# Decoder layer on one core: the last group of 512 tokens handled in two pairs of tiles, with the expert list built behind its ranks

### What does this kernel compute?

```python
x = x + ssd_block(layernorm(x))                  # scan, y * silu(z), RMS norm, @ out_proj
x = x + xattn(layernorm(x), ctx_1024)            # softmax(x ctx^T) ctx
xf = layernorm(x)
scores = softmax(xf @ gate_w.T)
_, idx = top_k(scores + gate_b, 6)
pos = rank of each (token, expert) pair within its expert
xb = zeros((E, 128, D)).at[expert, pos].set(xf[tok], mode='drop')
yb = (silu(xb @ w1.T) * (xb @ w3.T)) @ w2.T      # per expert
y = zeros_like(xf).at[tok].add(yb[...] * weight)
z = silu(xf @ ws1.T) * (xf @ ws3.T) @ ws2.T      # shared expert
return x + y + z
```

### Which lines change?

The first three groups keep their order. For the last one, a function `finale` on each engine takes the place of scan and tail:

- its tiles go in two pairs, early (0, 1) and late (2, 3), each with its own roots, attention, router, ranks and slots; the pairs alternate in each engine's program, and transposes of the early pair go to banks DD instead of B;
- the gate of this group is done on VectorE, and the state behind its last tile isn't made;
- GpSimd issues the scatters of the group before from the beginning of the scan on, between its other work, and those of the last group as the pairs' slots come;
- the list of experts is made right behind the ranks of the late pair, between the parts of the shared expert; SyncE stores the last group's output behind the first loads of weights.

The scatters around the roots of the first three groups stand where they stood.

```diff
+        def turned(g, t):
+            return (DD if g == LAST and t < 2 else B)[t % 2]
@@ SyncE
             for q in range(RING):
                 first.append(number_of(sp, slice(LIST + q, LIST + q + 1), EXPERTS))
                 load_expert(q, first[q])
+            store_out(LAST)
             for b in range(2):
                 sp.wait_ge(sent[b].sem, sent[b].of(GROUPS // 2 - 1))
@@ GpSimd
-            scatter(GROUPS - 1, range(TOP * TILES))
+            def finale(g):
+                early, late = PAIRS
+                scatter(g - 1, range(0, 2))
+                decayed_input(g, 0)
+                decayed_state(g, 0)
+                decayed_input(g, 1)
+                scatter(g - 1, range(2, 3))
+                decayed_state(g, 1)
+                decayed_input(g, 2)
+                scatter(g - 1, range(3, 4))
+                decayed_state(g, 2)
+                scatter(g - 1, range(4, 12))
+                gate_root(g, early)
+                scatter(g - 1, range(12, 14))
+                x1_root(g, early)
+                scatter(g - 1, range(14, 17))
+                gate_root(g, late, 2)
+                scatter(g - 1, range(17, 19))
+                x1_root(g, late, 2)
+                x2_root(g, early)
+                scatter(g - 1, range(19, TOP * TILES))
+                scatter(g, range(0, 1))
+                x2_root(g, late, 2)
+                scatter(g, range(1, TOP * TILES))
@@ ScalarE
+            def finale(g):
+                early, late = PAIRS
+                scan(g)
+                out_side(g, None, early)
+                rows_to_score(g, early)
+                out_side(g, None, late)
+                softmax(g, early)
+                probs_over(g, early)
+                rows_to_score(g, late)
+                route_in(g, early)
+                route_exp(g, early)
+                softmax(g, late)
+                probs_over(g, late)
+                route_in(g, late)
+                route_exp(g, late)
+                for n in range(len(SB)):
+                    shared_act(g, n)
@@ VectorE
+            def gate(g, t):
+                dve.wait_ge(s_ysum.sem, s_ysum.of(g, t + 1))
+                dve.wait_ge(s_z.sem, s_z.of(g, t + 1))
+                dve.tensor_tensor(yg[:, t, :], yg[:, t, :], zs[:, t, :], ALU.mult).then_inc(s_yg.sem, 1)
+            def finale(g):
+                early, late = PAIRS
+                scan_start(g)
+                for t in (0, 1, 2):
+                    masked_decay(g, t)
+                    next_state(g, t)
+                    scale_inter(g, t)
+                    if t:
+                        add_inter(g, t - 1)
+                        gate(g, t - 1)
+                    if t == 1:
+                        layer_out(g - 1, early)
+                scale_inter(g, 3)
+                masked_decay(g, 3)
+                add_inter(g, 2)
+                gate(g, 2)
+                block_out(g, early)
+                add_inter(g, 3)
+                gate(g, 3)
+                attention_rows(g, early)
+                layer_out(g - 1, late)
+                attention_max(g, early)
+                attention_sums(g, early)
+                block_out(g, late, 2)
+                attention_out(g, early)
+                attention_rows(g, late, 2)
+                router_rows(g, early)
+                choose_max(g, early)
+                attention_max(g, late)
+                choose(g, early)
+                attention_sums(g, late)
+                place(g, early)
+                attention_out(g, late)
+                router_rows(g, late, 2)
+                choose_max(g, late)
+                choose(g, late)
+                place(g, late)
+                first_counts()
+                shared_mult(g, 0)
+                active_list()
+                shared_mult(g, 1)
+                shared_mult(g, 2)
+                layer_out(g, ALL)
@@ TensorE
+            def finale(g):
+                early, late = PAIRS
+                rows(g, 0)
+                for t in (0, 1, 2):
+                    inter(g, t)
+                    if t == 0:
+                        rows(g, 1)
+                    new_state(g, t)
+                    skip(g, t)
+                    if t + 2 < TILES:
+                        rows(g, t + 2)
+                    if t == 1:
+                        shared_out(g - 1, early)
+                    heads_out(g, t)
+                inter(g, 3)
+                turn_yg(g, 0)
+                turn_yg(g, 1)
+                skip(g, 3)
+                project_out(g, 0)
+                project_out(g, 1)
+                heads_out(g, 3)
+                shared_out(g - 1, late)
+                turn_xl(g, 0)
+                turn_xl(g, 1)
+                turn_yg(g, 2)
+                turn_yg(g, 3)
+                attention_score(g, 0)
+                attention_score(g, 1)
+                project_out(g, 2)
+                turn_probs(g, early)
+                project_out(g, 3)
+                attend(g, early)
+                turn_xl(g, 2)
+                turn_xl(g, 3)
+                turn_xf(g, early)
+                attention_score(g, 2)
+                logits(g, early)
+                attention_score(g, 3)
+                turn_probs(g, late)
+                attend(g, late)
+                ranks(g, early)
+                turn_xf(g, late)
+                logits(g, late)
+                shared_in(g, 0)
+                ranks(g, late)
+                ...
```

More of the change, by code:

```diff
@@ L405, in rank, with rounds, pair_end @@
             return C[t // 2][:, D + t % 2 * EXPERTS:D + (t % 2 + 1) * EXPERTS]
-        def rounds(front, scan, tail_and_front):
+        ALL, PAIRS = range(TILES), (range(0, 2), range(2, 4))
+        def rounds(front, scan, tail_and_front, finale):
             front(0)
-            for g in range(GROUPS):
+            for g in range(LAST):
                 scan(g)
-                tail_and_front(g, g + 1 if g + 1 < GROUPS else None)
+                tail_and_front(g, g + 1)
+            finale(LAST)
+        def turned(g, t):
+            return (DD if g == LAST and t < 2 else B)[t % 2]
+        def pair_end(t):
+            return t // 2 * 2 + 2
         class Step:
@@ L550, in tail_and_front @@
                         fill_sum(4 * t, 4 * t + 4)
[L551 to L556, removed]
+                move_c(f)
+            def finale(g):
+                scan(g)
+            rounds(front, scan, tail_and_front, finale)
             sp.wait_ge(s_elist.sem, s_elist.of(0))
@@ L605, in _, with inverse_root @@
             pool.wait_ge(s_half.sem, s_half.of(0))
[L607 to L611, removed]
+            def inverse_root(slot, src, scale, count, var, done, tiles=ALL):
+                cut = slice(tiles[0], tiles[-1] + 1)
+                pool.tensor_scalar(var_eps[:, slot, cut], src[:, cut], scale, EPS, ALU.mult, ALU.add).then_inc(var.sem, 1)
+                pool.wait_ge(var.sem, count)
+                pool.tensor_tensor(rstd[:, slot, cut], var_eps[:, slot, cut], minus_half[:, cut], ALU.pow).then_inc(done.sem, 1)
             def front_root(g):
@@ L655, in scatter, with decayed_input @@
                         oob_is_err=False).then_inc(sent[b].sem, 16)
-            def scan(g):
[L658 to L673, removed]
+            def decayed_input(g, t):
+                if t == 0:
+                    pool.wait_ge(s_ecum.sem, s_ecum.of(g))
+                pool.wait_ge(s_xdt.sem, s_xdt.of(g, t + 1))
+                if g and t == 0:
+                    pool.wait_ge(m_state.sem, m_state.of(g - 1))
+                pool.tensor_tensor(per_head(xdec[:, t, :]), per_head(xdt[:, t, :]),
+                                   heads(e_end[:, t, :]), ALU.mult).then_inc(s_xdec.sem, 1)
@@ L681, in scan, with gate_root, x1_root @@
                     if t:
-                        gate(t - 1)
+                        gate(g, t - 1)
                     if g == 0 and t == 0:
                         front_root(1)
-                gate(TILES - 1)
+                gate(g, TILES - 1)
+            def gate_root(g, tiles=ALL, k=1):
+                pool.wait_ge(s_sumsq.sem, s_sumsq.of(g, tiles[-1] + 1))
+                inverse_root(2, sumsq[:], 1.0 / INNER, v_yg.of(g, k), v_yg, r_yg, tiles)
+            def x1_root(g, tiles=ALL, k=1):
+                pool.wait_ge(x1_mv.sem, x1_mv.of(g, tiles[-1] + 1))
+                inverse_root(3, mv[:, 2, :, 1], 1.0, v_x1.of(g, k), v_x1, r_x1, tiles)
@@ L697, in tail_and_front @@
-                inverse_root(3, mv[:, 2, :, 1], 1.0, g, t_var, t_rstd, 2)
-                behind = BEFORE_GATE_ROOT + (BEFORE_LAST_ROOT if last else BEFORE_FRONT_ROOT)
+                gate_root(g)
+                x1_root(g)
+                behind = BEFORE_GATE_ROOT + (BEFORE_FRONT_ROOT if g + 2 < GROUPS else BEFORE_LAST_ROOT)
                 scatter(g - 1, range(BEFORE_GATE_ROOT, behind))
@@ L833, in scan, with out_side @@
```

(222 more changed lines are left out.)

443 lines of the change are left out of this document (184 added, 259 removed).

### What did one profiled run look like?

One profiled execution on the slowest core, in us unless ns is written; L12 is line 12 of the kernel. 1 busy time (PEld: TensorE's weight loads), 2 busy tenths in 40 slices (PEclk: granted clock), 3 DMA queues, 4 the chain that ended last, 5 costly groups with the idle time before them and its releaser, 6 DMA issues.

```text
span 512.9 us, 8108 instructions
## 1 busy us (share of the span) xinstructions
PE 413.0 (81%) x2163; PEld 287.3 (56%) x2163; DVE 274.8 (54%) x929; ACT 213.9 (42%) x579; POOL 226.4 (44%) x238
## 2 busy tenths in 40 slices
PE   1987899899999899899989899965980099999900
PEld 1345667554677665577755458854640087777600
DVE  3578626679844668874475796434521034444500
ACT  2469235474943557482545576122300022322200
POOL 3002631310544467463453744567767424545540
PEclk9999769899799989979998989995696589999965
DMA  8402630690001142100100010100006758899425
GB/s 260 137 6 71 206 128 26 202 264 19 6 1 63 43 153 72 25 1 1 43 1 2 5 24 1 41 3 3 2 3 176 249 150 263 249 267 268 83 43 123
DMA packets 37077, 47.24 MB, mean 92 GB/s; under 512 B 10184, under 2 KB 31989, under 8 KB 36561
## 3 DMA queue, kind: packets, MB, share of 16 engines
q1 hardware_dynamic: 28416, 42.38, 26.5%
q0 software_dynamic: 8624, 4.43, 5.0%
HBM read 29.07 MB, written 36.16 MB: 127 GB/s over the span
## 4 chain that ended last, share of the span: by engine, by line
PE 38%; DVE 17%; issue 12%; DMA 12%; POOL 11%; ACT 6%; POOLq 1%; DVEq 0%; SPq 0%; ACTq 0%
DMA out<-zs,tab_s 10%; PE bank L1423 6%; PE bank L1410 5%; PE bank L1532 4%; POOL expert_rows L652 4%; PE bank L1383 3%; PE bank L1523 2%; PE bank L1661 2%; PE bank L1558 2%; POOL rstd L611 2%; DVE stats L957 2%; PE bank L1598 2%; PE bank L1612 2%; PE bank L1728 1%; DVE x L1165 1%
## 5 line engine op out<-in xcount | busy, mean ns | idle before, releaser
L652 POOL DMA_INDIRECT expert_rows<-xf,slot_i x96 | 98.5, 1026 | 30.1 <-issue 27.7
L664 POOL TENSOR_TENSOR xdec<-xdt,e_end 128x512 f32<-128x512 f32 x16 | 22.8, 1423 | 72.9 <-issue 39.0
L1006 DVE SCALAR_TENSOR_TENSOR conv<-raw,conv_w_s,conv 128x512 f32<-128x512 f32 x60 | 44.8, 750 | 17.0 <-ACT conv L776 15.5
L671 POOL TENSOR_TENSOR y_off<-y_off,zs 128x512 f32<-128x512 f32 x16 | 24.1, 1503 | 49.6 <-DVE y_off L1124 49.6
L1423 PE MATMUL bank<-xnt,w_in_s 128*128 128x512 f32 x80 | 43.1, 683 | 1.0 <-ACT xnt L757 1.0
L827 ACT ACTIVATE m_s<-bank,cum 128x128 f32<-128x128 f32 x128 | 35.0, 405 | 9.8 <-PE bank L1489 9.7
L1532 PE MATMUL bank<-xdt,m_s 128*128 128x64 f32 x256 | 33.9, 290 | 2.7 <-DVE m_s L1128 2.7
L1532 PEld LDWEIGHTS bank<-xdt,m_s 128*128 128x128 f32 x256 | 33.6, 209 | 3.4 <-DVE m_s L1128 3.0
L930 ACT ACTIVATE xdec<-bank 128x256 f32<-128x256 f32 x28 | 10.8, 384 | 58.7 <-PE bank L1716 58.7
L717 POOL DMA_INDIRECT out<-zs,tab_s x13 | 20.1, 1544 | 30.0 <-DVE zs L1365 18.4
L1558 PE MATMUL bank<-w_out_s,yg_t 128*128 128x256 f32 x128 | 29.6, 379 | 0.0
(11 more groups left out here) (207 smaller groups left out, 923.5 us busy)
## 6 DMA issues: line engine op xcount, KB each, us to landing
m_s<-w_main SPq DMA_DIRECT2D x16, 496.0 KB, 4.0
expert_rows<-blank SPq DMA_DIRECT2D x8, 642.0 KB, 4.3
y_off<-expert_rows SPq DMA_DIRECT2D x22, 160.5 KB, 3.3
expert_rows<-blank SPq DMA_DIRECT2D x4, 802.5 KB, 8.6
raw<-w_main SPq DMA_DIRECT2D x6, 496.0 KB, 4.4
conv<-w_main SPq DMA_DIRECT2D x6, 496.0 KB, 3.6
x_s<-x SPq DMA_DIRECT2D x4, 512.0 KB, 3.9
out<-o_s SPq DMA_DIRECT2D x4, 512.0 KB, 2.9
```

Source lines behind the costliest of these rows:

```text
L652: pool.indirect_dma_start(out=rows_dram, out_offset=bass.IndirectOffsetOnAxis(ap=slot_i[:, b, t, k:k + 1], axis=0), in_=xf[:, b, t, :], in ...
L1006: dve.scalar_tensor_tensor(out=conv[:, c, :], in0=raw[:, c, j:j + GROUP], scalar=conv_w_s[:, c, j:j + 1], in1=conv[:, c, :], op0=ALU.mult, ...
```

### What were the times without the change?

| | before |
|---|---|
| median of 3 runs (lowest to highest) | 512.36 us (510.89 to 519.13) |
| the profiled execution's own time | 514.72 us |
| its span | 512.9 us |
| mean granted TensorE clock | 0.882 |
| busy: PE / DVE / ACT / POOL | 81% / 54% / 42% / 44% |

### What did the forecast say?

Behind the last group's tail GpSimd's scatters, not arithmetic, were taken as the bound; starting twelve early moves the expert stage about 12.5 us: 512.4 - 12.5 = 499.9, called 500 us, between 493 and 507.

### Did it help?

New time over old: 0.9703, so faster.

| | before | changed |
|---|---|---|
| median | 512.86 us (4 runs) | 497.0 us (494.64 to 503.87, 4 runs) |
| ratio to before, 95% interval | | 0.9703 [0.9641, 0.9766] |
| span of the profiled execution | 512.9 us | 496.6 us |
| mean granted TensorE clock | 0.882 | 0.893 |
| busy: PE / DVE / ACT / POOL | 81 / 54 / 42 / 44% | 82 / 56 / 43 / 45% |

A forecast was written before the change was run, and what follows sets the result against it.

The forecast's parts named there:

- GpSimd's scatters bind, and the expert loop hangs on them: Behind the last group's tail: GpSimd is the bound, its 24 scatters go one each 1.28 us, and the expert loop waits.
- The early slots come 14 us before the old start of the scatters: Last group, early pair: from about 326 us, 34 us to its slots near 360, 14 us before 373.82.
- Sharing engines lengthens a pair's chain: Last group, gate to slots: four tiles need about 42 us, a pair 34, as handovers stay and in-order engines are shared.
- GpSimd is free in time: GpSimd in the last group: scatters of the group before start at the scan and are done by 355 us.
- the late slots are in time: Last group, late pair: slots expected at 372 us, needed by 377; coming at 392 would mean 516 us.
- the list comes about 12 us earlier: List of experts: behind the late ranks at about 376 us instead of 388.14, so the ring of weights fills in time.
- Four gates on VectorE hardly touch the scan: Last group's scan: four gates on VectorE, 0.7 us each, hardly disturb it.
- The whole expert stage moves by as much as the scatters: Expert stage behind the last scatter: all of it moves by about 12.5 us, from 512.4 to 499.9 us.
- the scatters' term: GpSimd's last 24 scatters: they end about 12.5 us earlier.
- The prediction's own ends of the train: Last group's scatters on GpSimd: from 360, 30.7 us plus a 1.3 us root, ending near 392 us instead of 404.2.

### Why was the prediction right, and which of its terms were mis-sized?

**The main cause.** The expert loop can't start before the last group's 24 scatters, issued by GpSimd one each 1.28 us, are in DRAM and SyncE, which asks for the experts' rows, has issued the weights. In the kernel before the scatters came last: SyncE waited 5.1 us for them. They started when all four tiles had their slots (373.82 us); now half of them start with the early pair's slots (353.79). Counted from the start of the last group (GpSimd's first decayed input), the first scatter came 18.55 us earlier, the last 17.31, and the copy that ends the kernel 15.22. With all 24 scatters held for the late slots, and everything else as changed, the ratio to the kernel before went from 0.970 to 0.986: half of the gain hangs on that one overlap.

**Two conditions, both met by the change.** GpSimd has to be free when the early slots come. With the old group's scatters left behind the scan, the last scatter came 11.56 us later, counted from the early pair's first inverse root, and the ratio was 0.984. And the weights' loads must be out of SyncE's way. With the list made behind the shared expert again, the scatters ended as early as in the changed kernel, yet rows were asked for 7.71 us later and the ratio was 0.990. The list made early alone, in the kernel before, gave 0.993. So neither earlier scatters nor an earlier list is worth more than about 1% by itself; together they gave 3%, as rows are asked for when the later of the two is done. The list's shift (16.24 us) equals the gain, but it isn't the cause by itself.

**Point by point.**

- *GpSimd's scatters bind, and the expert loop hangs on them.* Right, by the runs just told, with SyncE's weights close behind. (SyncE first asked for rows at 407.72 us in the kernel before; the 408.24 of the prediction is the load that the chain of waits goes through.)
- *The early slots come 14 us before the old start of the scatters.* Mis-sized: counted from the start of the group the first scatter came 18.55 us earlier. The prediction let the early pair begin with the third tile's sum (326 us) and gave it 34 us to its slots. From the end of that sum (324.79) it took 28.32. The pair did not wait for it: its two gates were done at 321.25, and TensorE turned (transposed) both tiles from 322.16 on, before the third tile's sum began at 324.11. TensorE's instructions in order of time show it in the changed kernel:

```profile
319.70 1.90 PE L1658 MATMUL bank<-xdt,m_s 128*128 128x64 f32 x16
...
322.16 1.09 PE L1511 MATMUL bank<-cs,y_off 128*128 128x128 f32 x8
```

- *Sharing engines lengthens a pair's chain.* Less than allowed for. From the last gate's end to the slots the four tiles took 41.51 us before (331.73 to 373.24). The early pair took 31.86 (321.25 to 353.11) and the late one 35.45 (330.88 to 366.33), beside each other on the same engines.
- *GpSimd is free in time, the late slots are in time, the list comes about 12 us earlier.* Right in direction, cautious in size: the old scatters ended at 349.0 us (355 forecast), the late slots came at 366.33 (372), the list at 371.89 (376).
- *Four gates on VectorE hardly touch the scan.* The trace agrees: the third sum began 20.94 us behind the start of the group, 21.21 before. What they are worth by themselves was not tried.
- *The whole expert stage moves by as much as the scatters.* This step failed: 2.09 of 17.31 us were lost behind the last scatter. The start of the last scatter and the request for rows lay 5.62 us apart, 4.52 before, with loads of weights in flight in both. With four of the eight loads moved behind the rows, and the output's store forward with that, the gap was 2.31 us. A rest of some 1 us falls to the expert loop: from the first result added to the last copy it took 77.39 us, 76.33 before. The same stretch took 75.47 to 78.09 us in all the traces, so this rest can't be put to the change.

The forecast of 500 us thus had a gain of 12.5 us from the right mechanism, where 15 were measured: the scatters' term was 4.8 us too small (17.31 measured), and the loss behind the last scatter, 2.1 us, was missing. The two partly cancel, so the total came out closer than its parts. (The prediction's own ends of the train, 392 and 404.2, give 12.2 us and not 12.5, which changes nothing.)

### What carries over to other kernels?

Where a stage ends in a train of equal issues on one in-order engine, ask when its first piece could go, and not only how fast a piece is: here, holding the train until all tiles had their slots cost half of the gain. Check that the engine is empty by then, and that what the next stage needs from other queues is already on its way. When two quantities move by the same amount as the time, move each alone before one of them is called the cause: here each alone gave 1% at most, and both together 3%.

### What did the runs show of the hardware?

How long a scatter takes to land depended on what the other queue was moving. From the start of the last scatter until it was done took 2.10 us in four kernels where SyncE's transfers were over or nearly over by then: with the list alone moved early, with the scatters held, with the old scatters left behind the scan, and with half of the weights put off. It took 4.32 us in the kernel before, with loads of weights under way, and 5.41 in the changed one, with the last loads and the store of the output under way. The windows of the changed kernel around that moment (busy us and instructions of PE, PEld, DVE, ACT and POOL, then granted clock, the DMA engines' busy share and GB/s):

```profile
380.00:384.00 4.00, 1.59 (x8) 1.05 (x6) 0.76 (x2) 0.00 (x0) 3.09 (x4) 0.94 0.97 323
384.00:388.00 4.00, 0.00 (x0) 0.00 (x0) 0.00 (x0) 0.00 (x0) 1.08 (x2) 0.50 1.06 345
388.00:392.00 4.00, 0.00 (x0) 0.00 (x0) 0.00 (x0) 0.00 (x0) 0.00 (x0) 0.50 0.93 307
```

While the last scatter waited to land (384.41 to 389.82 us), the DMA engines' mean busy share was 1.06 and then 0.93. The Trainium skill ("DMA: Bandwidth & Descriptors", section "Queues, rings and completion order") says that each DMA engine takes turns between the queues that have work, a packet at a time; the traces fit that, in that a scatter beside loads of 0.5 MB took 2.1 to 2.6 times as long as one alone, but they do not show the turns themselves. The Trainium skill (the same page, section "Anatomy of one DMA — SWDGE (gpsimd) path") puts the fixed cost of a DMA from GpSimd at about 2.0 us; the 2.10 us without loads, in which the transfer itself is contained, lie near it.
